# Maximum's products first in a step, and the sums of a step in two halves behind either pair of scores

## The chip, the cores and the metric

One core of one Trainium2 chip runs the whole program. The metric is the device time of one execution in microseconds (us). The kernel before has a median of 1228.82 us over three runs (1225.43 to 1236.83).

## The reference

The reference is two transformer blocks on a sequence of 2048 tokens of width 128, each with causal attention of 16 heads of width 8, a residual, a layer norm, a feed-forward part, a residual and a layer norm:

```
q, k, v = x @ Wq, x @ Wk, x @ Wv          # 16 heads of 8; layer 0 with biases, 4 key groups and rope
scores  = q @ k.T / sqrt(8), causal
probs   = softmax(scores)
x = layernorm(x + (probs @ v) @ Wo + bo)
x = layernorm(x + ffn(x))                 # layer 0: one gelu; layer 1: silu gate and two gelu layers
```

The softmax is over up to 2048 keys and subtracts the row's maximum, which the kernel computes ahead.

## The kernel before

The attention of a layer is done in four quads of four heads (g = 0 to 3). A quad has 36 steps (`STEPS`): the queries are cut into four chunks of 512, and for chunk c there are 4c steps with one full tile of 128 keys and three diagonal steps. The step numbers u at which the chunks begin are 0, 3, 10 and 21 (`STEP0`). Most steps are 512 columns wide; steps 2, 7, 18 and 33 have 256.

The work of a step on each engine:

- PE (`step`, L669 to L694) computes two pairs of score products (`scores`, L632 to L648, line L645), transposed, one pair for two heads; the two products of a pair run in two halves of the rows of the array. They land in ST, a ring of three PSUM banks. A pair may be written when the first exponential of the pair before has freed its bank (`s_exp`).
- ACT takes the exponential of each of the four (L897) into `probs`, which has four slots, so four steps.
- PE multiplies the probabilities of the step two earlier (`LAG` = 2) with the values (`sums`, L650 to L667, line L664): four products in fp32, each in its own quarter of the array's columns and two records each, added into the one bank OT over all steps of a chunk. A column of ones gives the softmax's denominator.
- At the end of a chunk ACT copies OT to memory (`keep_sums`, L876 to L879, line L878); PE may begin the next chunk's sums when that is done (`s_oe`).

The same steps also prepare the maxima of the next quad (in layer starts, of later chunks of the first quad). A "maximum's product" (`max_pair`, L592 to L619, lines L611 and L617 for the causal mask) is queries times keys into one of two pairs of PSUM banks (MX), and DVE reduces it to row maxima (L1042). A quad has 72 of them: 60 with 1024 columns to reduce, 8 with 768 and 4 with 512. PE may write the next when the reduction two before is done (`s_red`). `DONE` and `START_DONE` spread them over the steps by cost: two in most steps, one in steps 2, 7, 18 and 33, three in steps 9, 17, 25 and 35; three or four in the first 14 steps of a layer's first quad; none from step 18 of the last quad on. When a chunk's reductions are complete, DVE makes the row maximum with five small instructions (L1048 to L1058); PE turns it (`max_rows`, L627), ACT copies it (L874, between the second and third exponential of a step), and SP places it by four DMAs (L381) into the rows of the queries, where it takes part in the score product. A quad has four such rows of maxima, one for each chunk; that of chunk 3 is made in step 18 and used from step 21.

GpSimd clears the upper triangle of diagonal tiles (L482) before their sums and copies the values of the next quad (L469). SP also loads the queries and keys of the next quad as scores of this one are done with them. From step 19 of the last quad on, PE does the output stages of finished tiles in `out_stages` (L717, L725, L736), between the sums and the second pair of scores. All waits are written out by hand; each engine works its list in order.

Of the kernel before, what the change touches and what calls it, by code (L numbers as in the profile page):

```python
# [26 lines left out]
CH = 512  # L27
NC = T // CH
TPC = CH // P
NT = T // P  # L30
QUADS = H // 4
# [48 lines left out]
NSTEP = len(STEPS)  # L80
STEP0 = [min(u for u in range(NSTEP) if STEPS[u][0] == c) for c in range(NC)]
LAST = [u for u in range(NSTEP) if u + 1 == NSTEP or STEPS[u + 1][0] != STEPS[u][0]]
WIDTH = [sum(CH - t0 for _, t0, _ in tiles) for _, tiles in STEPS]
DIAG = [u for u in range(NSTEP) if STEPS[u][1][0][0] >= TPC * STEPS[u][0]]
LAG = 2
SLOTS = 4
# [76 lines left out]
def use(L, *what):  # L163
    return NUSE * L + USE[what]
# [12 lines left out]
def program(nc, x_in, xT_in, pack, rows, cos, sin, out):  # L177
    with ExitStack() as ctx:
        def sb(name, shape, dt=F32):
            return ctx.enter_context(nc.sbuf_tensor(name, shape, dt))  # L180

        def psum(name, shape):
            return ctx.enter_context(nc.psum_tensor(name, shape, F32))

        def sem(name):
            return ctx.enter_context(nc.semaphore(name))
# [23 lines left out]
        Vq = sb("Vq", [P, NT, 4, 32])  # L210
        work = sb("work", [P, 8 * 1024])
        probs = work[:, :].rearrange("p (s j n) -> p s j n", s=SLOTS, j=4)
# [29 lines left out]
        OT = psum("OT", [P, 512])  # L242
# [52 lines left out]
        s_vq = sem("s_vq")  # L295
# [6 lines left out]
        s_exp = sem("s_exp")  # L302
        s_tri = sem("s_tri")
        s_pv = sem("s_pv")
        s_oe = sem("s_oe")
# [25 lines left out]
        def q_src(c):  # L331

            return (Qn, c * CH) if c < NC - 1 else (Qr, 0)
# [221 lines left out]
        def _(pe):  # L555
# [36 lines left out]
            def max_pair(L, g, b):  # L592

                n = NMAX * (QUADS * L + g) + b
                c, i, a0, heads, k, width = PAIRS[b]
                Q, at = q_src(c)
                K = Kr if c == NC - 1 else Kn
                if b == 0 or PAIRS[b - 1][0] != c:
                    if c == NC - 1:
                        pe.wait_ge(s_qr, 32 * (QUADS * L + g + 1))  # L600
                    else:
                        pe.wait_ge(s_n[c], 64 * (QUADS * L + g + 1))
                if c == NC - 1 and PAIRS[b - 1][4] != k or b == MAX_END[2]:
                    pe.wait_ge(s_kr[k], 32 * (QUADS * L + g + 1))
                if n >= 2:
                    pe.wait_ge(s_red, n - 1)
                for x in range(heads):
                    dst = [MX[:, 2 * (n % 2) + h, x * width:(x + 1) * width] for h in range(2)]
                    for h in range(2):
                        rows = slice(ROWS * h, ROWS * h + MROW)  # L610
                        mm = pe.matmul(dst[h], Q[rows, a0 + x, at + i * P:at + (i + 1) * P],  # L611
                                       K[rows, a0 + x, k * CH:k * CH + width], start=True, stop=k < c)
                    if k == c:
                        for part, sel in enumerate((ident16, ident_sw)):
                            for h in range(2):
                                rows = slice(ROWS * h, ROWS * (h + 1))
                                mm = pe.matmul(dst[h][:, i * P:(i + 1) * P], sel[rows, :], mask16[rows, part, :],  # L617
                                               start=False, stop=part == 1)
                mm.then_inc(s_max, 1)  # L619
# [12 lines left out]
            def scores(L, g, u, a):  # L632
                G = QUADS * L + g
                c, tiles = STEPS[u]
                Q, at = q_src(c)
                K = Kr if c == NC - 1 else Kn
                if u == STEP0[c] and a == 0:
                    pe.wait_ge(s_mq[c % 2], 64 * (2 * G + c // 2 + 1))
                n = use(L, g, u, 2 * a)
                if n + 1 >= RING:  # L640
                    pe.wait_ge(s_exp, n + 1 - RING + 1)
                for tile, t0, col in tiles:
                    for h in range(2):
                        rows = slice(ROWS * h, ROWS * h + MROW + 3)
                        mm = pe.matmul(ST[:, (n + h) % RING, col:col + CH - t0], K[rows, a, tile * P:(tile + 1) * P],  # L645
                                       Q[rows, a, at + t0:at + CH], start=True, stop=True)
                        if tile == tiles[-1][0]:
                            mm.then_inc(s_st, 1)  # L648

            def sums(L, g, u, new):  # L650

                G = QUADS * L + g
                c, tiles = STEPS[u]
                if u == STEP0[c]:
                    if not (new and c == 0):
                        pe.wait_ge(s_oe, NC * G + c)
                    pe.wait_ge(s_vq, NC * G + c + 1)
                if u in DIAG:
                    pe.wait_ge(s_tri, len(DIAG) * G + DIAG.index(u) + 1)
                else:  # L660
                    pe.wait_ge(s_exp, use(L, g, u, 3) + 1)
                for tile, t0, col in tiles:
                    for j in range(4):
                        mm = pe.matmul(OT[32 * j:32 * j + 32, t0:CH], Vq[:, tile, j, :],  # L664
                                       probs[:, u % SLOTS, j, col:col + CH - t0], start=(tile == 0),
                                       stop=(u in LAST and tile == tiles[-1][0]), skip_group_check=True)
                mm.then_inc(s_pv, 1)  # L667

            def step(L, g, u):  # L669

                more, new = g < QUADS - 1, g == 0 and u < CUT
                done = START_DONE if new else DONE
                first = 0 if u == TURN else done[u]
                count = done[u + 1] - first
                ahead = 1 if u >= TURN else 0

                def max_pairs(part):

                    if more or not ahead:
                        for b in range(first + count * part // 2, first + count * (part + 1) // 2):  # L680
                            max_pair(L, g + ahead, b)

                scores(L, g, u, 0)
                max_pairs(0)
                if rows_of(g, u):
                    max_rows(L, *rows_of(g, u))
                if u >= LAG:
                    sums(L, g, u - LAG, g == 0)
                elif g:
                    sums(L, g - 1, NSTEP + u - LAG, False)  # L690
                max_pairs(1)
                if not more and u >= OUT_STEP:
                    out_stages(L, u - OUT_STEP, EARLY)
                scores(L, g, u, 1)  # L694

            def attention(L):
                for b in range(MAX_END[0] if L else 0, START_DONE[0]):
                    max_pair(L, 0, b)
                    if b == MAX_END[0] + 1:
                        max_rows(L, 0, 0)  # L700
                for g in range(QUADS):
                    for u in range(NSTEP):
                        step(L, g, u)
                for u in range(NSTEP - LAG, NSTEP):
                    sums(L, QUADS - 1, u, False)

            def turn_sums(L, tile):

# [138 lines left out]
        def _(act):  # L847
# [33 lines left out]
            def steps(L, g, first, end):  # L881
                G = QUADS * L + g
                more = g < QUADS - 1
                for u in range(first, end):
                    c = STEPS[u][0]
                    for j in range(4):
                        if j == 2 and rows_of(g, u):
                            keep_rows(L, *rows_of(g, u))
                        if j == 2 and u == STEP0[c] + LAG - 1 and (g or c):
                            keep_sums(L, *((g, c - 1) if c else (g - 1, NC - 1)))  # L890
                        if j == 3 and not more and 0 <= u - OUT_STEP - 1 < EARLY:
                            keep_attention(L, u - OUT_STEP - 1)
                        n = use(L, g, u, j)
                        act.wait_ge(s_st, n + 1)
                        if g or u >= SLOTS:
                            act.wait_ge(s_pv, NSTEP * G + u - SLOTS + 1)
                        act.activation(probs[:, u % SLOTS, j, 0:WIDTH[u]], ST[:, n % RING, 0:WIDTH[u]],  # L897
                                       ACT.Exp).then_inc(s_exp, 1)
# [317 lines left out]
```

## Time and profile before

| | |
|---|---|
| median of three runs | 1228.82 us |
| profiled execution, its own time | 1237.68 us |
| its span, first to last instruction | 1235.9 us |
| busy share of the span: PE, DVE, ACT, GpSimd | 77%, 65%, 58%, 13% |
| mean granted clock of TensorE | 0.923 of 2.4 GHz |

The shares are means over the whole program. The attention fills two stretches, about 58 to 514 us and 592 to 1063 us of the span; what stands between and behind is projections and feed-forward. The page of the profile gives a chain of waits for the whole execution; the timeline gives single instructions, merged where neighbours are alike; the windows give the busy time of each engine in a chosen stretch.

### The profile page before, as it was taken

Reading aid. Unit: us, or ns where it says so; the run is one execution under the profiler, and the core shown is the slowest. Engines: PE = TensorE matmul, PEld = TensorE weight load, DVE = VectorE, ACT = ScalarE, POOL = GpSimd, SP = SyncE. Lnnn points to the kernel's source line nnn. Section 1 sums busy time; section 2 is a strip of 40 time slices with the busy share of each in tenths; the row PEclk is TensorE's granted clock in tenths of the full one; section 3 lists DMA queues with packets and bytes.
Section 4 is the critical chain, followed back from the end, with each engine's and each line's share of the span. In section 5 each row is a group of like instructions: output and inputs, shape, how many; then the busy total and the mean of one; then the engine's idle time right before and its main releaser. Section 6 shows DMA issues by size and latency. Waiting matters only on the chain.

```text
span 1235.9 us, 19301 instructions
## 1 busy us (share of the span) xinstructions
PE 954.4 (77%) x7264; PEld 340.0 (28%) x7264; DVE 806.1 (65%) x1082; ACT 710.7 (58%) x1368; POOL 155.2 (13%) x319
## 2 busy tenths in 40 slices
PE   6577777777777777796777877777777778799996
PEld 3221212222121213363212221212122123344544
DVE  8988788687878862347986777588878753310402
ACT  2145777677777766643345677577767766522321
POOL 2100002012000211221000020002011300100000
PEclk9577999999999989998678798799999989999998
DMA  5640000001000000007100010100001000000000
GB/s 193 213 157 14 28 21 14 27 14 34 14 27 21 14 1 2 1 8 235 34 1 27 14 34 3 37 15 21 14 27 34 2 1 1 1 1 0 18 1 17
DMA packets 38028, 41.42 MB, mean 34 GB/s; under 512 B 4272, under 2 KB 36272, under 8 KB 37808
## 3 DMA queue, kind: packets, MB, share of 16 engines
q1 hardware_dynamic: 36080, 32.79, 8.6%
q10 hardware_dynamic: 1856, 7.42, 1.6%
q8 instruction: 57, 0.93, 0.3%
q14 instruction: 35, 0.29, 0.1%
HBM read 26.16 MB, written 13.63 MB: 32 GB/s over the span
## 4 chain that ended last, share of the span: by engine, by line
PE 68%; DVE 14%; ACT 13%; issue 3%; DMA 1%; POOL 0%; POOLq 0%; SPq 0%; DVEq 0%; ACTq 0%
PE OT L664 22%; PE ST L645 14%; ACT work L897 12%; PE MX L611 11%; DVE maxp L1042 10%; PE ST L831 9%; PE MX L617 2%; PE MX L768 2%; PE MX L717 1%; PE ST L782 1%; PE ST L820 1%; PE ST L627 1%; PE ST L570 1%; PE MX L736 1%; DVE X L1087 1%
## 5 line engine op out<-in xcount | busy, mean ns | idle before, releaser
L897 ACT ACTIVATE work<-ST 128x512 f32<-128x512 f32 (+1 forms) x1152 | 593.3, 572 | 294.0 <-PE ST L645 289.9
L1042 DVE TENSOR_REDUCE maxp<-MX 128x2 f32<-128x1024 f32 (+2 forms) x576 | 654.3, 1163 | 163.7 <-PE MX L617 90.4
L664 PE MATMUL OT<-work,Vq 128*32 128x512 f32 (+3 forms) x2560 | 321.8, 583 | 2.1 <-POOL work L482 2.1
L645 PE MATMUL ST<-Qn,Kn 51*128 51x512 bf16 (+3 forms) x768 | 133.8, 366 | 110.6 <-ACT work L897 110.6
L611 PE MATMUL MX<-Kn,Qn 48*128 48x512 bf16 (+3 forms) x768 | 145.6, 382 | 31.4 <-DVE maxp L1042 23.5
L645 PE MATMUL ST<-Qr,Kr 51*128 51x512 bf16 (+3 forms) x512 | 92.6, 368 | 81.5 <-ACT work L897 81.3
L831 PE MATMUL ST<-work,W 128*128 128x512 f32 x256 | 110.2, 592 | 0.0
L611 PE MATMUL MX<-Kr,Qr 48*128 48x512 bf16 (+3 forms) x512 | 97.2, 385 | 6.9 <-DVE maxp L1042 6.0
L479 POOL TENSOR_TENSOR waited<-mhalf 128x4 f32<-128x4 f32 x96 | 19.1, 199 | 607.9 <-ACT work L897 607.9
L645 PEld LDWEIGHTS ST<-Qn,Kn 51*128 51x128 bf16 x768 | 37.0, 98 | 190.2 <-ACT work L897 157.8
L664 PEld LDWEIGHTS OT<-work,Vq 128*32 128x32 f32 x2560 | 58.7, 113 | 96.3 <-issue 54.6
L611 PEld LDWEIGHTS MX<-Kn,Qn 48*128 48x128 bf16 x768 | 39.5, 98 | 162.8 <-issue 85.4
L482 POOL TENSOR_SCALAR_AFFINE_SELECT work<-work 128x512 f32<-128x512 f32 x128 | 79.9, 636 | 0.3 <-issue 0.2
L1070 DVE TENSOR_TENSOR Y<-MX,R 128x512 f32<-128x512 f32 x4 | 2.8, 689 | 116.7 <-PE MX L768 116.7
L831 PEld LDWEIGHTS ST<-work,W 128*128 128x128 f32 x256 | 48.6, 190 | 60.7 <-issue 60.7
L645 PEld LDWEIGHTS ST<-Qr,Kr 51*128 51x128 bf16 x512 | 24.4, 94 | 138.1 <-ACT work L897 125.5
L617 PE MATMUL MX<-mask,ident 64*128 64x128 bf16 x512 | 60.6, 236 | 0.0
L617 PE MATMUL MX<-mask,ident_sw 64*128 64x128 bf16 x512 | 59.8, 233 | 0.0
L611 PEld LDWEIGHTS MX<-Kr,Qr 48*128 48x128 bf16 x512 | 24.8, 95 | 96.3 <-issue 59.0
L1096 DVE RECIPROCAL rden<-MX 128x16 f32<-128x16 f32 x32 | 8.2, 258 | 66.0 <-PE MX L717 65.9
L953 ACT ACTIVATE work<-ST,W 128x512 f32<-128x512 f32 x16 | 11.0, 687 | 43.9 <-PE ST L831 43.9
L1087 DVE TENSOR_SCALAR X<-Y,mean_var,rstd 128x128 f32<-128x128 f32 x64 | 19.5, 367 | 25.2 <-POOL rstd L531 25.2
(107 smaller groups left out, 653.3 us busy)
## 6 DMA issues: line engine op xcount, KB each, us to landing
Kr<-k_all SPq DMA_DIRECT2D x64, 96.0 KB, 2.4
Qn<-q_all SPq DMA_DIRECT2D x48, 96.0 KB, 2.3
Kn<-k_all SPq DMA_DIRECT2D x48, 96.0 KB, 2.4
W<-pack ACTq DMA_DIRECT2D x1, 3658.0 KB, 15.1
q_all<-O SPq DMA_DIRECT2D x8, 384.0 KB, 2.7
k_all<-O SPq DMA_DIRECT2D x8, 384.0 KB, 3.3
q_all<-O SPq DMA_DIRECT2D x8, 256.0 KB, 3.0
k_all<-O SPq DMA_DIRECT2D x8, 256.0 KB, 3.3
```

The source lines that it names most:

```text
L479: pool.tensor_tensor(waited[:, :], mhalf[:, :], mhalf[:, :], ALU.add)
L482: ins = pool.affine_select(out=p, in_=p, compare_op=ALU.is_ge, fill=0.0, base=0, pattern=[[0, 4], [1, P]], channel_multiplier=-1)
L570: mm = pe.matmul(plain, w("Wq1" if L else "Wq"), xt, start=True, stop=True)
L611: mm = pe.matmul(dst[h], Q[rows, a0 + x, at + i * P:at + (i + 1) * P], K[rows, a0 + x, k * CH:k * CH + width], start=True, stop=k < c)
L617: mm = pe.matmul(dst[h][:, i * P:(i + 1) * P], sel[rows, :], mask16[rows, part, :], start=False, stop=part == 1)
L645: mm = pe.matmul(ST[:, (n + h) % RING, col:col + CH - t0], K[rows, a, tile * P:(tile + 1) * P], Q[rows, a, at + t0:at + CH], start=True, s ...
L664: mm = pe.matmul(OT[32 * j:32 * j + 32, t0:CH], Vq[:, tile, j, :], probs[:, u % SLOTS, j, col:col + CH - t0], start=(tile == 0), stop=(u i ...
L768: mm = pe.matmul(MX[:, c % 2, i * P:(i + 1) * P], hid[:, slot, k, i * P:(i + 1) * P], w(weight, k, D), start=(k == 0), stop=(k == KH - 1))
L831: mm = pe.matmul(half[n % 2], w(weight, k, HID)[:, m * P:(m + 1) * P], hid[:, slot, k, :], start=(k == 0), stop=(k == KH - 1))
L897: act.activation(probs[:, u % SLOTS, j, 0:WIDTH[u]], ST[:, n % RING, 0:WIDTH[u]], ACT.Exp).then_inc(s_exp, 1)
L1042: dve.reduce_max(maxp[:, c % 2, 4 * i:4 * i + 4, k].rearrange("p (a h) -> p h a", h=2) [:, :, a0:a0 + heads], MX[:, 2 * (n % 2):2 * (n % 2 ...
L1087: ins = dve.tensor_scalar(X[:, TPC * c + i, :], Y[:, ln % 2, i, :], mean_var[:, ln % 2, i, 0:1], rstd[:, ln % 2, i:i + 1], ALU.subtract, A ...
```

## The change

In `step`, the first part of the step's maximum's products is issued ahead of the first score pair rather than behind it. The sums of a step are issued in two halves of 256 columns of OT: part 0 at the place where all sums stood, part 1 behind the second score pair. The waits stand in part 0 and the signal that the sums are done (`s_pv`) in part 1. A tile with no column in a half has no product in it. ACT's `keep_sums` moves from ahead of the third exponential of the second step of a chunk to ahead of the first exponential of its third step.

```diff
-            def sums(L, g, u, new):
+            def sums(L, g, u, part):
...
+                if part == 0:
+                    if u == STEP0[c]:
+                        if g or c:
+                            pe.wait_ge(s_oe, NC * G + c)
+                        pe.wait_ge(s_vq, NC * G + c + 1)
+                    if u in DIAG:
+                        pe.wait_ge(s_tri, len(DIAG) * G + DIAG.index(u) + 1)
+                    else:
+                        pe.wait_ge(s_exp, use(L, g, u, 3) + 1)
                 for tile, t0, col in tiles:
+                    n0, n1 = max(t0, part * CH // 2), (part + 1) * CH // 2
                     for j in range(4):
-                        mm = pe.matmul(OT[32 * j:32 * j + 32, t0:CH], Vq[:, tile, j, :],
-                                       probs[:, u % SLOTS, j, col:col + CH - t0], start=(tile == 0),
-                                       stop=(u in LAST and tile == tiles[-1][0]), skip_group_check=True)
-                mm.then_inc(s_pv, 1)
+                        if n0 < n1:
+                            mm = pe.matmul(OT[32 * j:32 * j + 32, n0:n1], Vq[:, tile, j, :],
+                                           probs[:, u % SLOTS, j, col + n0 - t0:col + n1 - t0],
+                                           start=(tile == 0 and part == 0), stop=(u in LAST and tile == tiles[-1][0]),
+                                           skip_group_check=True)
+                if part:
+                    mm.then_inc(s_pv, 1)
...
+                max_pairs(0)
                 scores(L, g, u, 0)
-                max_pairs(0)
                 if rows_of(g, u):
                     max_rows(L, *rows_of(g, u))
-                if u >= LAG:
-                    sums(L, g, u - LAG, g == 0)
-                elif g:
-                    sums(L, g - 1, NSTEP + u - LAG, False)
+                earlier = (g, u - LAG) if u >= LAG else (g - 1, NSTEP + u - LAG)
+                if earlier[0] >= 0:
+                    sums(L, *earlier, 0)
                 max_pairs(1)
                 if not more and u >= OUT_STEP:
                     out_stages(L, u - OUT_STEP, EARLY)
                 scores(L, g, u, 1)
+                if earlier[0] >= 0:
+                    sums(L, *earlier, 1)
...
-                        if j == 2 and u == STEP0[c] + LAG - 1 and (g or c):
+                        if j == 0 and u == STEP0[c] + LAG and (g or c):
                             keep_sums(L, *((g, c - 1) if c else (g - 1, NC - 1)))
```

## Rows read from the trace of the kernel before

**Rows 1.** The page's chain that ended last: shares of the span by engine.

```profile
PE 68%; DVE 14%; ACT 13%; issue 3%; DMA 1%; POOL 0%; POOLq 0%; SPq 0%; DVEq 0%; ACTq 0%
```

**Rows 2.** Waits: engine, line, releaser: us in total, times, longest.

```profile
PE ST L645 <- ACT work L897: 191.9, 286, 0.8
```

**Rows 3.** Timeline, PE, one plain step: start, us, what, idle before.

```profile
330.39 0.39 PE L645 MATMUL ST<-Qn,Kn 51*128 51x512 bf16 x2 [0.69 <-ACT work L897]
330.62 0.38 PE L611 MATMUL MX<-Kr,Qr 48*128 48x512 bf16 x2
330.93 1.07 PE L664 MATMUL OT<-work,Vq 128*32 128x512 f32 x8
331.93 0.39 PE L611 MATMUL MX<-Kr,Qr 48*128 48x512 bf16 x2
332.15 0.38 PE L645 MATMUL ST<-Qn,Kn 51*128 51x512 bf16 x2
333.22 0.39 PE L645 MATMUL ST<-Qn,Kn 51*128 51x512 bf16 x2 [0.69 <-ACT work L897]
```

**Rows 4.** Timeline, ACT, the same stretch.

```profile
329.23 0.60 ACT L878 ACTIVATE O<-OT 128x512 f32<-128x512 f32 x1 [0.16 <-PE OT L664]
329.74 2.16 ACT L897 ACTIVATE work<-ST 128x512 f32<-128x512 f32 x4
332.57 2.16 ACT L897 ACTIVATE work<-ST 128x512 f32<-128x512 f32 x4 [0.67 <-PE ST L645]
```

**Rows 5.** Timeline, DVE: the plain step, and two runs of reductions.

```profile
331.04 2.54 DVE L1042 TENSOR_REDUCE maxp<-MX 128x2 f32<-128x1024 f32 x2 [0.29 <-PE MX L611]
...
322.06 5.86 DVE L1042 TENSOR_REDUCE maxp<-MX 128x2 f32<-128x1024 f32 x5 [0.29 <-PE MX L611]
...
112.61 9.17 DVE L1042 TENSOR_REDUCE maxp<-MX 128x2 f32<-128x1024 f32 x8 [1.18 <-PE MX L611]
```

**Rows 6.** Timeline, PE: sums of 256 columns and the product behind.

```profile
293.65 0.64 PE L664 MATMUL OT<-work,Vq 128*32 128x256 f32 x8
294.22 0.39 PE L611 MATMUL MX<-Kn,Qn 48*128 48x512 bf16 x2
```

**Rows 7.** Windows, exponentials alone: stretch, length, ACT busy (count), clock, DMA.

```profile
121.29:187.74 66.45, 45.69 (x90) 1.00 0.10 29
...
296.84:402.92 106.08, 74.08 (x145) 1.00 0.07 22
...
654.26:729.80 75.54, 45.71 (x89) 0.84 0.09 25
```

**Rows 8.** Lines by form, 296.84 to 402.92: busy us, mean ns, idle before.

```profile
L1042 DVE TENSOR_REDUCE maxp<-MX 128x2 f32<-128x768 f32 x8 | 7.7, 959 | 3.0 <-PE MX L617 3.0
...
L1042 DVE TENSOR_REDUCE maxp<-MX 128x4 f32<-128x512 f32 x4 | 2.8, 693 | 2.2 <-PE MX L617 2.2
```

**Rows 9.** Timeline, DVE, row maximum made in step 18, next reduction.

```profile
349.49 0.22 DVE L1048 TENSOR_REDUCE mx<-maxp 128x16 f32<-128x64 f32 x1
...
350.38 0.18 DVE L1058 TENSOR_TENSOR nmax<-mres,nmax 128x16 bf16<-128x16 f32 x1
352.36 0.69 DVE L1042 TENSOR_REDUCE maxp<-MX 128x4 f32<-128x512 f32 x1 [1.79 <-PE MX L617]
```

**Rows 10.** Timeline, PE, a step with output work: the score pairs.

```profile
1028.06 0.39 PE L645 MATMUL ST<-Qr,Kr 51*128 51x512 bf16 x2 [0.69 <-ACT work L897]
...
1030.29 0.39 PE L645 MATMUL ST<-Qr,Kr 51*128 51x512 bf16 x2
1031.37 0.39 PE L645 MATMUL ST<-Qr,Kr 51*128 51x512 bf16 x2 [0.69 <-ACT work L897]
```

**Rows 11.** Timeline, SP, placing of the row of maxima of chunk 3.

```profile
351.66 2.74 SPq L381 DMA_DIRECT2D Qr<-mrow  x4
```

**Rows 12.** The page's DMA issues: count, KB each, us to landing.

```profile
Qr<-q_all SPq DMA_DIRECT2D x16, 96.0 KB, 2.4
```

**Rows 13.** Timeline, PE, first scores of step 21.

```profile
358.69 0.39 PE L645 MATMUL ST<-Qr,Kr 51*128 51x512 bf16 x2 [0.78 <-ACT work L897]
```

More of the change, by code:

```diff
@@ L648, in scores @@
                             mm.then_inc(s_st, 1)
-            def sums(L, g, u, new):
+            def sums(L, g, u, part):
                 G = QUADS * L + g
                 c, tiles = STEPS[u]
[L654 to L661, printed above, removed]
+                if part == 0:
[7 more added lines that the diff above has]
+                        pe.wait_ge(s_exp, use(L, g, u, 3) + 1)
                 for tile, t0, col in tiles:
+                    n0, n1 = max(t0, part * CH // 2), (part + 1) * CH // 2
                     for j in range(4):
-                        mm = pe.matmul(OT[32 * j:32 * j + 32, t0:CH], Vq[:, tile, j, :],
-                                       probs[:, u % SLOTS, j, col:col + CH - t0], start=(tile == 0),
-                                       stop=(u in LAST and tile == tiles[-1][0]), skip_group_check=True)
-                mm.then_inc(s_pv, 1)
+                        if n0 < n1:
[5 more added lines that the diff above has]
+                    mm.then_inc(s_pv, 1)
             def step(L, g, u):
@@ L704, in attention @@
                 for u in range(NSTEP - LAG, NSTEP):
-                    sums(L, QUADS - 1, u, False)
+                    for part in range(2):
+                        sums(L, QUADS - 1, u, part)
             def turn_sums(L, tile):
```

## The prediction, made before the change was built or timed

> **What bounds the kernel now.** I read four views in this order: the chain of waits, the waits by engine, the timeline of one step on each engine, and the windows of the four quads of a layer. The chain spends 68% of the span on PE, but also 14% on DVE and 13% on ACT [rows 1]: it passes from engine to engine, so no single one is the limit. The longest wait that recurs is PE's first score pair waiting for an exponential, 191.9 us in 286 places, never over 0.8 [rows 2]. It is one wait per step of the attention.
>
> One plain step shows how it comes about [rows 3]. Starts on PE: scores 0 at 330.39, maximum's product at 330.62, sums at 330.93, second maximum's product at 331.93, scores 1 at 332.15, the next step's scores 0 at 333.22. From start to start the pieces take 0.23, 0.31, 1.00 and 0.22, and scores 1 another 0.23: 1.99 of a step of 2.83. The other 0.84 lies between scores 1 and the next scores 0. The bank ring has three places, so a score pair needs the first exponential of the pair before it. Scores 1 start at 332.15, ACT begins at 332.57 [rows 4], and PE goes on at 333.22: a loop of 1.07 from one score pair to the next. Before scores 1 that loop lies under 1.76 us of PE work; before scores 0 nothing lies in it. So the step is PE's row of work plus one bare loop. ACT has its four exponentials done in 2.16 [rows 4], DVE its two reductions in 2.54, idle 0.29 [rows 5].
>
> **The change, part by part.** *The order.* After it each half step is maximum's product, score pair, half of the sums. Between two score pairs PE then has half the sums and a maximum's product, both times, and either loop of 1.07 lies under it. What limits a half step is the longest of three: PE, the loop, DVE.
>
> *PE's half.* A product 0.22, a score pair 0.23, the way into the sums 0.09 (0.31 less 0.22 [rows 3]), half the sums. Of the half the trace has the exact shape: eight records of 256 columns, 293.65 to the next product at 294.22, 0.57 [rows 6]. Sum 1.11, a step 2.22, against 1.99 now: the split costs PE 0.23, since what a group costs beside its columns is paid twice. The 2048 records it adds need no other price; they are in the 0.57. This 0.23 lies in idle time of 0.84.
>
> *The loop.* 1.07 a half, 2.14 a step; ACT 2.16. *DVE.* Reductions that find their products ready run five in 5.86 or eight in 9.17 [rows 5], 1.17 or 1.15 each; I take 1.16, 2.32 a step. So DVE becomes the bound of a plain step, with PE 0.10 behind it and ACT 0.16: from 2.83 to 2.32. PE's products now stand ahead of the scores and wait for the reduction two before. That holds the scores behind them, but a product is issued one whole reduction before DVE wants it, so at DVE's pace ACT loses nothing.
>
> *One quad of 36 steps*, from 106.08 [rows 7]. DVE's own work: 60 full reductions by 1.16, 69.6; eight of 768 columns, 7.7; four of 512, 2.8 [rows 8]; four chains that make the row maximum, 1.07 from 349.49 to the end of the last at 350.56 and some 0.03 to get in [rows 9], 4.4. Sum 84.5. To this the places where DVE must stay idle:
> - Step 18, where PE waits for the maximum's chain and DVE then for PE: 1.79 now [rows 9]. Half of the sums goes out from in front of the next product: 1.3.
> - Four steps with one product and 256 columns: PE needs about 1.8 (two score pairs by half of 0.23, two halves of sums by 0.66, a product 0.22), DVE 1.16: 0.6 each, 2.4.
> - Keeping the sums moves from the middle of one step to the head of the next on ACT, because the second half comes last in the step. It stands behind two exponentials; PE's next sums wait for it. With scores 1 at 0, the exponentials run from 0.42 to about 1.5, keeping takes 0.60 [rows 4], and PE gets its sums at 2.11 rather than 1.41. Behind PE's wait stand a maximum's product and scores 1; behind ACT's stand the next exponentials. I take 0.65 for each, four a quad, 2.6; below it is nothing if DVE's two waiting products cover it, above it is 1.2, if the 0.51 that ACT spends (329.23 to 329.74 [rows 4]) comes on top.
> - A step with a row of maxima puts one more activation between the second and third exponential; the loop behind it becomes longer by some 0.35, four times, 1.4.
>
> Sum 84.5 + 7.7 = 92.2, a gain of 13.9 a quad or 0.386 a step. Steps with products at this pace: 22 of the first quad, 36, 36, and 18 of the last, twice: 224, worth 86.5. The 14 first steps of a layer's first quad have three or four products each and run at DVE's pace already: nothing, and no loss, as DVE stays the bound there.
>
> *The last quad's steps with output work* have 3.31: scores 0 at 1028.06, scores 1 at 1030.29, scores 0 at 1031.37 [rows 10]. Half of the sums (0.43 of the 1.09) goes into the second gap, which stays at the loop's 1.08 as half the sums with their way in, behind scores 1, is only 0.89. Gain 0.42 in 13 steps of each layer, 11 in all.
>
> *Other queues.* GpSimd's clearing of the diagonal tiles is hidden by the step that lies between a tile's last exponential and its sums, now and after; a plain step loses 0.5, and where the clearing had no more to spare, PE would wait up to that in 12 steps a quad. Its copies of the values wait for the signal of the sums, half a step later than now, and are wanted many steps on. On SP the row of maxima of chunk 3 is the tight one: issued from 351.66 for 2.74 [rows 11], landing 2.4 behind the last if it is like a load of queries [rows 12], so about 356.8, against scores at 358.69 [rows 13]. Steps 18 to 20 shrink by about 1.2: 0.7 is left. Nothing, up to 0.5 in each of 8 places if it lands late.
>
> Sum: 86.5 + 11 = 97.5 off the profiled execution's 1237.7, 1140. That execution lies 8.9 above the median of 1228.8; the same loss from the median gives 1131. I say **1134**, as the stalls were counted one by one and some will fall on the same steps.
>
> **A rule against the change.** A change from row tiles to column tiles costs 0.09 going in, and 0.14 of each group is not for columns (0.57 for 256, 1.00 for 512) [rows 3, 6]. The Trainium skill, TensorEngine Tiling (Array Packing), Key Properties, says that changing the tiling mode drains the engine; the change makes two more such switches in a step. By that rule the split costs at least a drain on either side, and the rows give it as the 0.23, too little to decide.
>
> **The rivals.**
> 1. *The engines hold each other up more than counted*: with PE at 2.22, ACT at 2.16 and DVE at 2.32, any stall of one is not made good, and only half of the gain comes. 97.5 / 2: 1189 on the profiled time, 1180 on the median. For it: three engines within 7%, and eight stalls a quad. Against: the products give DVE two reductions of cover. Chance 0.24.
> 2. *The stalls are covered and the clock holds.* Of the same 22 steps the layer 1 quad took 75.54 at a clock of 0.84, the layer 0 quad 66.45 at 1.00 [rows 7]: 9 us are the clock's. If PE's shorter idle times spare these, and DVE's waiting products cover half of what the keeping and the rows of maxima were priced at (2.6 + 1.4 a quad, 25 in 224 steps): 1134 - 9 - 12 = 1113. The Trainium skill, TensorE: Matmul & The Clock Gate, HAM oscillation, says that idle gaps between bursts of products bring the clock down; here a quad with 0.84 idle in every plain step was granted 1.00 [rows 7], so the trace bears it out for no gap of the plain steps. Chance 0.12.
> 3. *Nothing comes of it*: the score pairs still wait a whole step's worth, since a half's loop turns out longer than 1.07 (it would have to be 1.4). Both ends of the loop are read at one place only, but the trace repeats it. 1225. Chance 0.06.
> 4. *Slower*: half the sums cost nearly what the whole cost. Place: the second group of each step, between scores 1 and the next product. If 256 columns took 1.00, PE would need 1.99 + 0.09 + 1.00 = 3.08, 0.25 over today's step, in 224 steps 56: about 1285. It decides from a half of 0.92 on. Against it stands the 0.57 of the same shape. Chance 0.04.
> The change could also do less than it says in the four steps a quad whose 256 columns lie wholly in the second half; that is within the 2.4 above.
>
> **How the numbers follow.** Forecast 0.54, with a range of its own from 1112 to 1160 (the keeping between 0 and 1.2, the late row, the clock's 9 either way). The range must leave out no more than 2 in 10: 1104 to 1194 takes in the forecast, rival 2 and most of rival 1, and leaves out rivals 3 and 4 and tails. Within 1% is about what a measurement can tell from no change. Faster by over 1%: forecast, rivals 1 and 2, less a small tail, 0.88; within: 0.07; slower: 0.05.
>
> **What would show it.** Plain steps of about 2.32 in place of 2.83; PE's wait for the exponential down from 191.9 to under 60; DVE's reductions in long runs without idle time, DVE's share of the chain well up; the sums with 4608 records, 256-column groups at 0.57; a new wait of PE's sums for the kept sums of ACT, 0.5 to 0.7 in some 30 places; output steps near 2.89. Wrong if plain steps stay over 2.6, if a half of the sums takes over 0.7, or if PE waits more for DVE than DVE's cadence of 1.16 allows.

## The result, and the profile after

The changed kernel takes 1103.7 us (median of four runs, 1101.2 to 1105.9) against 1232.8 for the kernel before in the same measurement (1225.4 to 1243.4): a ratio of 0.8946, with a 95% interval from 0.8871 to 0.9021. The forecast of 1134 had the direction and most of the mechanism; the time lies 0.3 below the low end of the range. The profiled execution after took 1105.85, its span 1104.1. Of the runs of the kernel before that go with the experiments below, one of 1249.6 was in a slower state and is left out of their medians.

The page of the changed kernel, busy shares and the chain by engine, which answers to [rows 1]:

```profile
PE 965.3 (87%) x9312; PEld 388.1 (35%) x9312; DVE 788.6 (71%) x1082; ACT 709.4 (64%) x1368; POOL 155.0 (14%) x319
...
PE 59%; DVE 29%; ACT 6%; issue 4%; DMA 1%; POOL 0%; POOLq 0%; SPq 0%; DVEq 0%; ACTq 0%
```

ACT's share of the chain fell from 13% to 6%, DVE's rose from 14% to 29%. PE's own waits in the changed kernel (engine, line, releaser: us, times, longest):

```profile
PE MX L611 <- DVE maxp L1049: 50.4, 92, 2.2
PE ST L627 <- DVE nmax L1065: 23.0, 13, 2.0
PE OT L667 <- ACT O L885: 12.9, 22, 0.8
...
PE ST L645 <- ACT work L904: 4.1, 10, 0.8
```

The wait of the first scores for an exponential, 191.9 before [rows 2], is 4.1. What is late next is DVE (50.4, where it was 29.5), and the sums that wait for the kept sums (12.9), which is new. A plain step on PE, which answers to [rows 3], and a run of reductions on DVE in the same steps, which answers to [rows 5]:

```profile
330.01 0.39 PE L611 MATMUL MX<-Kn,Qn 48*128 48x512 bf16 x2
330.23 0.38 PE L645 MATMUL ST<-Qr,Kr 51*128 51x512 bf16 x2
330.54 0.64 PE L667 MATMUL OT<-work,Vq 128*32 128x256 f32 x8
331.12 0.39 PE L611 MATMUL MX<-Kn,Qn 48*128 48x512 bf16 x2
331.34 0.38 PE L645 MATMUL ST<-Qr,Kr 51*128 51x512 bf16 x2
331.65 0.64 PE L667 MATMUL OT<-work,Vq 128*32 128x256 f32 x8
332.22 0.39 PE L611 MATMUL MX<-Kn,Qn 48*128 48x512 bf16 x2
```

```profile
324.59 12.19 DVE L1049 TENSOR_REDUCE maxp<-MX 128x2 f32<-128x1024 f32 x11
...
341.65 3.48 DVE L1049 TENSOR_REDUCE maxp<-MX 128x2 f32<-128x1024 f32 x3
```

From 330.01 to 332.22 a step is 2.21 where it was 2.83. PE has no idle entry; each half is 0.22 + 0.31 + 0.57 as worked out. The run of eleven cannot simply be divided by its count: the view merges into it two shorter reductions, of 0.69 and 0.96. In the run of three all have 1024 columns; the last takes its full 1.22, so the starts lie 1.13 apart. That is less than the 1.16 that the prediction gave DVE, and 2.26 in a step, 0.04 more than PE needs.

### The profile page after: what moved, and what is told of

Its sections match the earlier page's. It is cut to its first block, busy times and chain, and to the rows that moved or that the text cites. A ratio compares the mean times of both kernels' runs of the same rounds, so it can differ in the third digit from the quotient of the medians.

```text
span 1104.1 us, 23428 instructions
## 1 busy us (share of the span) xinstructions
PE 965.3 (87%) x9312; PEld 388.1 (35%) x9312; DVE 788.6 (71%) x1082; ACT 709.4 (64%) x1368; POOL 155.0 (14%) x319
## 4 chain that ended last, share of the span: by engine, by line
PE 59%; DVE 29%; ACT 6%; issue 4%; DMA 1%; POOL 0%; POOLq 0%; SPq 0%; DVEq 0%; ACTq 0%
DVE maxp L1049 23%; PE OT L667 17%; PE MX L611 10%; PE ST L838 10%; PE ST L645 9%; ACT work L904 4%; PE MX L617 2%; PE MX L775 2%; PE MX L724 2%; PE ST L789 1%; ACT O L885 1%; PE ST L827 1%; PE ST L627 1%; PE ST L570 1%; PE MX L743 1%
## 5 line engine op out<-in xcount | busy, mean ns | idle before, releaser
L1049 DVE TENSOR_REDUCE maxp<-MX 128x2 f32<-128x1024 f32 (+2 forms) x576 | 636.5, 1161 | 66.1 <-PE MX L617 46.2
L667 PE MATMUL OT<-work,Vq 128*32 128x256 f32 (+1 forms) x4608 | 360.8, 390 | 14.1 <-ACT O L885 12.9
L667 PEld LDWEIGHTS OT<-work,Vq 128*32 128x32 f32 x4608 | 97.7, 110 | 167.3 <-issue 130.4
L645 PE MATMUL ST<-Qn,Kn 51*128 51x512 bf16 (+3 forms) x768 | 131.3, 359 | 4.6 <-ACT work L904 2.1
L617 PE MATMUL MX<-mask,ident_sw 64*128 64x128 bf16 x512 | 57.9, 227 | 0.0
L960 ACT ACTIVATE work<-ST,W 128x512 f32<-128x512 f32 x16 | 11.0, 688 | 43.9 <-PE ST L838 43.9
L957 ACT ACTIVATE work<-ST,W 128x512 f32<-128x512 f32 x16 | 11.0, 688 | 42.3 <-PE ST L838 42.3
```

Source lines behind the costliest of these rows:

```text
L667: mm = pe.matmul(OT[32 * j:32 * j + 32, n0:n1], Vq[:, tile, j, :], probs[:, u % SLOTS, j, col + n0 - t0:col + n1 - t0], start=(tile == 0 a ...
L1049: dve.reduce_max(maxp[:, c % 2, 4 * i:4 * i + 4, k].rearrange("p (a h) -> p h a", h=2) [:, :, a0:a0 + heads], MX[:, 2 * (n % 2):2 * (n % 2 ...
```

## The experiments

Each is told as its edit, what was put down before it ran, the measurement, and what follows. Medians are of four runs, except where said. The runs were made in three sets, each on a chip of its own; the kernel before, run beside each set, had 1233.1, 1235.3 and 1234.7. Of the lengths of steps and quads, each is the time from the first exponential of one to the first of the next.

**Products first alone.** Only the order changes; the sums are whole, in their old place. The edit is against the kernel before.

```diff
+                max_pairs(0)
                 scores(L, g, u, 0)
-                max_pairs(0)
```

> The kernel before with the maximum's product ahead of the first scores, sums whole in their old place. Theory A (each half step is limited by the longest of PE, the loop of 1.07 and DVE): from scores 0 to scores 1 PE has 0.23 + 1.09 + 0.22 = 1.54, from scores 1 to scores 0 only 0.45, so the loop's 1.07: a plain step of 2.61, 0.22 under before, some 49 us in 224 steps, output steps unchanged at 3.31: about 1180. Rival B (the sums behind the second scores are what does it, the order alone gives nothing because the wait only moves): plain step 2.83, 1225 to 1235. On the first 14 steps of a layer's first quad, 62.8 and 62.4 before and 57.0 and 57.9 after: if the order of the products gave that, they are under 59 here; if the halves gave it, they stay at 62.

1180.9, ratio 0.9574 [0.9496, 0.9652]. A plain step on PE, sums to sums:

```profile
370.34 1.07 PE L664 MATMUL OT<-work,Vq 128*32 128x512 f32 x8
371.34 0.39 PE L611 MATMUL MX<-Kn,Qn 48*128 48x512 bf16 x2
371.57 0.38 PE L645 MATMUL ST<-Qr,Kr 51*128 51x512 bf16 x2
371.79 0.38 PE L611 MATMUL MX<-Kn,Qn 48*128 48x512 bf16 x2
372.63 0.39 PE L645 MATMUL ST<-Qr,Kr 51*128 51x512 bf16 x2 [0.47 <-ACT work L897]
372.95 0.64 PE L664 MATMUL OT<-work,Vq 128*32 128x512 f32 x4
```

2.61, as theory A had it: from scores 1 (371.57) to scores 0 (372.63) lies the loop of 1.06, now with one product under it, the rest of it bare. The first 14 steps of the two layers took 62.8 and 63.8, where they had 62.8 and 62.4: the order alone gives nothing there.

**Halves alone.** The changed kernel with the product put back behind the first scores.

```diff
-                max_pairs(0)
                 scores(L, g, u, 0)
+                max_pairs(0)
```

> The changed kernel with the maximum's product back behind the first scores: only the halves of the sums and the move of the keeping. Theory A: from scores 1 to scores 0 PE has 0.23 + 0.66 = 0.89, so the loop's 1.07; from scores 0 to scores 1 0.23 + 0.31 + 0.57 + 0.22 = 1.33: a plain step of 2.40, output steps 2.89 as in the changed kernel, in all about 1140 to 1150. Rival B (the two parts only work together): plain step 2.83 and 1225 or more. First 14 steps: under 59 if the halves gave their gain, at 62 if the order did.

1142.0, ratio 0.9249 [0.9184, 0.9314]. On PE:

```profile
363.00 0.39 PE L645 MATMUL ST<-Qr,Kr 51*128 51x512 bf16 x2
...
364.34 0.38 PE L645 MATMUL ST<-Qr,Kr 51*128 51x512 bf16 x2
364.65 0.64 PE L667 MATMUL OT<-work,Vq 128*32 128x256 f32 x8
365.41 0.39 PE L645 MATMUL ST<-Qr,Kr 51*128 51x512 bf16 x2
```

From scores 0 to scores 1 1.34, from scores 1 to scores 0 1.07: a step of 2.41, again theory A. Half the sums (with their way in 0.88) are not quite as long as the loop. The first 14 steps: 60.6 and 60.3, a part of what the two together gave.

**Both halves in the old place.** Products first, the two halves one behind the other, and the keeping of the sums back in its old place. The edit is against the changed kernel.

```diff
                 if earlier[0] >= 0:
-                    sums(L, *earlier, 0)
+                    for part in range(2):
+                        sums(L, *earlier, part)
...
                 scores(L, g, u, 1)
-                if earlier[0] >= 0:
-                    sums(L, *earlier, 1)
...
-                        if j == 0 and u == STEP0[c] + LAG and (g or c):
+                        if j == 2 and u == STEP0[c] + LAG - 1 and (g or c):
```

> Maximum's products first and the sums in two halves, but both halves in the old place of the sums. Against the kernel with products first and whole sums this has only the price of the split, and it lies on the path. Theory A: a group costs 0.14 beside its columns, the way in (0.09) is paid once here, so 0.14 more a step: plain step 2.75, some 30 us over that kernel, about 1210. Rival C (the price of a half lies in the change between row and column tiles, so two halves together cost nothing): plain step 2.61 and the same time as that kernel.

1174.6, ratio 0.9514 [0.9433, 0.9595]: no more than products first with whole sums. The sums and the product behind them:

```profile
369.73 1.07 PE L667 MATMUL OT<-work,Vq 128*32 128x256 f32 x16
370.74 0.39 PE L611 MATMUL MX<-Kn,Qn 48*128 48x512 bf16 x2
```

Sixteen records in 1.01 where eight took 1.00: a second group straight behind the first costs 0.01. Theory A fell on this and rival C holds. What a group costs beside its columns, 0.09 in and 0.14 more, is the price of coming from row tiles and going back, not of the group. The type changes from bf16 to fp32 and back at the same two places, and no run here parts the one from the other. The Trainium skill, TensorEngine Tiling (Array Packing), Key Properties, says that changing the tiling mode drains the engine; the trace agrees with that, with about 0.23 for going in and back.

**PE kept busy in step 18 of the kernel before.** Fourteen products that nobody uses, into the bank that the row of maxima is about to fill, while PE waits for the maximum of chunk 3.

```diff
                 n = use(L, g, c)
-                pe.wait_ge(s_nmax, NC * (QUADS * L + g) + c + 1)
                 if n >= RING:
                     pe.wait_ge(s_exp, n - RING + 1)
+                if c == 3:
+                    for _ in range(14):
+                        pe.matmul(ST[:, n % RING, 0:2 * P], ident16[:, :], mask16[:, :, :].rearrange("p a n -> p (a n)"),
+                                  start=True, stop=True)
+                pe.wait_ge(s_nmax, NC * (QUADS * L + g) + c + 1)
```

> The kernel before with 14 products of 256 columns (about 1.5 us at the full clock) that nobody uses, issued by PE in step 18 of each quad while it waits some 2 us for the maximum of chunk 3. Theory D (PE's stall there is what lets the clock fall to 0.5 for several steps in some quads, which made the quads of before with equal work last 106 to 115 us): the granted clock stays at 1.00 in steps 18 to 23, the quads with equal work agree within 1 us of each other at 106, and the median falls by 10 to 20 us, to 1212 to 1222. Rival E (the clock falls for another reason): the episodes of 0.5 are still there and the time is 1225 to 1240, or more by what the products add where the clock is low.

1212.3, ratio 0.9821 [0.9755, 0.9887]: more work, and some 21 less time. Windows of steps 18 to 23 and of the whole of layer 1's second quad, exponentials alone (stretch, length, ACT busy and count, clock, DMA), in the kernel before:

```profile
784.38:810.10 25.72, 12.15 (x26) 0.67 0.12 33
729.80:845.07 115.27, 74.09 (x145) 0.90 0.07 20
```

and with the busy wait:

```profile
773.41:792.72 19.31, 12.15 (x26) 1.00 0.14 43
720.14:827.66 107.52, 74.08 (x145) 0.98 0.07 22
```

The six steps go from 25.7 to 19.3 at a clock of 1.00 for 0.67, with the same work in them. Steps 18 to 35 now take 54.2 in every quad with products; before they took 54.3 to 63.4. Theory D holds for what follows step 18: with its wait of 2.05 left idle, the clock fell to 0.50 there in six of the eight quads, for 3 to 24 us; with the wait filled it fell in none. The quads do not agree within 1 us, though: the second quad of each layer still takes 107.5 where the third takes 106.0, with a mean clock of 0.97 ahead of step 18. There the clock falls in steps 4 and 5; in the kernel before it also fell near step 10 of four quads. These short falls do not follow the wait of step 18, and their cause is open.

**The same in the changed kernel.** The same edit.

> The changed kernel with the same 14 unused products in PE's wait of step 18. Theory D (the clock): step 18 is 4.8 in all quads instead of up to 6.9, some 7 us in all: 1095 to 1099. Rival E (the changed kernel has no clock loss left): 1102 to 1106. Against the kernel before with the same products, at 1212, it gives the change's gain without the clock: 113 to 117 by theory D.

1097.8, ratio 0.8885 [0.8848, 0.8923]; 5.9 under the changed kernel. Its four quads with equal work take 92.17 to 92.19, where those of the changed kernel took 92.18 to 93.67. So the changed kernel still had 6 us of it, where the kernel before had some 21.

**The two parts with the clock held.** Products first alone, and halves alone, with the busy wait (both edits as above).

> Products first, sums whole, and the 14 unused products in PE's wait of step 18, to be set against the kernel before with the same products (1212): the order's gain without the clock. From the quads of the run without them, whose undisturbed stretches sum to 98.6 a quad against 106.0: 7.4 in 6.2 quads, 46: theory A 1164 to 1168. If the order's gain were partly the clock's: 1175 or more.

> Halves of the sums only, and the unused products in step 18: the halves' gain without the clock. Undisturbed stretches of the run without them sum to 95.5 a quad against 106.0: 10.5 in 6.2 quads, 65, output steps 11, first steps 4: theory A 1130 to 1136. Both parts alone would then give 46 + 80, and together 114 (1212 to 1098): less than the sum, because together PE and not the loop is the limit.

1167.5 and 1129.9. From 1212.3 the order alone gives 44.8, the halves alone 82.4, both 114.5, less than the 127.2 of the single parts. Part of that is PE: the two savings in a plain step, 0.22 and 0.42, would leave 2.19, and together the step ends not with the loop (2.14) but with PE (2.22), which makes some 7 us in 224 steps. The rest was not looked into.

**Half the reduction.** DVE reduces the first half of each product's columns, so that the maximum is over half of the keys. One run.

```diff
-                                   .rearrange("p h (a n) -> p h a n", a=heads), AX_X).then_inc(s_red, 1)
+                                   .rearrange("p h (a n) -> p h a n", a=heads)[:, :, :, 0:width // 2],
+                                   AX_X).then_inc(s_red, 1)
```

> The changed kernel with DVE reducing only the first half of the columns of each maximum's product (the maximum is then over half of the keys). Theory A (plain steps are at PE's 2.22 and DVE just keeps pace; the first 14 steps of a layer's first quad are at DVE's pace): plain steps stay at 2.16 to 2.22, the first 14 steps go from 57 to under 48. Rival G (DVE sets the plain step): plain steps fall below 2.16. Rival H (the first 14 steps are held by the row maxima and their placing, not by the reductions): they stay over 54.

1027.9. Plain steps stay where they were, with DVE idle in each of them. PE and DVE of this kernel:

```profile
312.76 0.39 PE L611 MATMUL MX<-Kn,Qn 48*128 48x512 bf16 x2
...
314.98 0.39 PE L611 MATMUL MX<-Kn,Qn 48*128 48x512 bf16 x2
```

```profile
314.30 0.69 DVE L1049 TENSOR_REDUCE maxp<-MX 128x2 f32<-128x512 f32 x1 [0.41 <-PE MX L611]
```

2.22 a step: PE sets the plain step, not DVE (theory A against G). The first 14 steps of the two layers fall to 41.6 and 41.0: those are mostly DVE's (against H). But the undisturbed quad falls too, from 92.2 to 87.7: in step 18, where PE waits for the chain (3.7 for 4.76), in steps 9, 25 and 35 with three products, and in steps 4, 22 and 28. So DVE, 0.04 slower than PE in each plain step, still holds PE up where its arrears come due.

**Whole sums in a chunk's last step.** Then ACT can keep them where it did, and the next chunk's sums find them kept.

```diff
                     n0, n1 = max(t0, part * CH // 2), (part + 1) * CH // 2
+                    if u in LAST:
+                        n0, n1 = (t0, CH) if part == 0 else (0, 0)
...
-                if part:
+                if part == (0 if u in LAST else 1):
...
-                        if j == 0 and u == STEP0[c] + LAG and (g or c):
+                        if j == 2 and u == STEP0[c] + LAG - 1 and (g or c):
```

> The changed kernel, but the sums of the last step of each chunk are made whole in the first place, so that ACT can keep them before the third exponential, as before. Theory A (the wait of PE's sums for the kept sums, 12.9 us in 22 places and up to 22 on the weight loads, with the delay of the exponentials behind the keeping, is a loss on the path): the steps at a chunk's start lose 0.3 to 0.6 each, 30 places, 1090 to 1097 against the changed kernel's 1103.7. Rival B (the whole sums bring back 0.39 of bare loop in that step and it comes to the same): 1101 to 1106.

1106.1, ratio 0.8947 [0.8902, 0.8991]: nothing gained, as rival B had it, but not for its reason. The steps at the chunks' starts are shorter (steps 1, 2 and 4 of a quad 2.57, 2.33, 2.69 for 2.62, 2.62, 3.08), and step 18 is longer in seven of the eight quads than with the clock held (4.4 to 6.3 for 4.76, or 3.97 in a last quad). With the busy wait added:

> The changed kernel with whole sums in a chunk's last step and the unused products in step 18. The run without them had the steps at the chunks' starts shorter (2.57, 2.33, 2.69 for 2.62, 2.62, 3.08) but lost the same by a lower clock in step 18 of nearly every quad (5.6 to 6.3 for 4.76). If that is all, 90.8 a quad and 1087 to 1092. If the whole sums cost what they save: 1096 to 1099, as the changed kernel with the unused products.

1092.1, ratio 0.8851 [0.8809, 0.8893], quads of 90.8 for 92.2. The saving is real, 5.7 against the changed kernel with the same busy wait, and the clock had taken it back: this kernel loses 14.0 by it, where the changed kernel lost 5.9.

**The turn one step earlier.** The next quad's products begin in step 17, and the row of maxima of chunk 3 stays in step 18.

```diff
-TURN = STEP0[3] - 3
+TURN = STEP0[3] - 4
...
-           min(u for u in range(NSTEP) if DONE[u] >= MAX_END[2]) + 2: (0, 2), TURN: (0, 3)}
+           min(u for u in range(NSTEP) if DONE[u] >= MAX_END[2]) + 2: (0, 2), TURN + 1: (0, 3)}
```

> The changed kernel with the turn to the next quad's maxima one step earlier (step 17) while the row of maxima of chunk 3 stays in step 18: the last products of a chunk then stand one step ahead of their row, and PE has work while DVE makes the maximum. Theory D (PE's wait of 2.04 in step 18 is bare, and lets the clock fall in some quads): step 18 goes from 4.76 to under 3.0, the clock stays at 1.00 in steps 18 to 20 of all quads, 8 quads by 1.5 to 2 and some 6 us for the clock, 1082 to 1090. Rival F (the wait only moves, to the same chain one step earlier or to the scores of step 21 for the placed row): 1100 to 1106.

1095.9, ratio 0.8867 [0.8828, 0.8906]. The wait of 2.04 for the maximum is gone; what is left ahead of the row in step 18 is this:

```profile
311.88 0.33 PE L627 MATMUL ST<-ident,nmax 128*12 128x128 bf16 x3 [0.29 <-ACT work L904]
```

Steps 18 to 35 take 45.77 in every quad with products, so the clock no longer tells them apart. But the quads only fall from 92.2 to 90.9, not by 2: step 18 is 2.0 shorter (2.77 for 4.76), while steps 16 and 21 are 0.8 and 0.6 longer (3.14 and 3.03 for 2.34 and 2.40), as the products are dealt out over other steps. The output work of the last quads also begins one step earlier, as `OUT_STEP` follows `TURN`; those quads fall by more, to 91.8 from the 94.2 of the changed kernel with the clock held. Theory D held for the wait and the clock, rival F for a good part of the time.

**Both together.**

> The changed kernel with both the turn one step earlier and whole sums in a chunk's last step, the two versions that took something off. If they add: quads of 89.6 to 90, 1086 to 1091. If the wait that the earlier turn left in steps 16 and 20 takes the place of the saving: 1094 to 1097, as with the earlier turn alone.

1090.3 (1089.5 to 1096.2), ratio 0.8851 [0.8807, 0.8896], quads of 90.2. They add only in part. It is the shortest time of the kernels here that reduce all columns, though not told apart from the 1092.1 above, and none of its runs overlaps with those of the changed kernel (from 1101.2 up); in the ratios, which carry the spread of the kernel before, the intervals do overlap.

## Why the prediction was right or wrong

The profiled executions differ by 1237.7 - 1105.9 = 131.8. By the steps of the sum:

- **The plain step: right in the mechanism, wrong in what bounds it.** The loop of 1.07 was the wait, and each part alone gave the step that the loop sets (2.61 and 2.41). PE's half of 1.11 was met to 0.01. The step that failed is "DVE becomes the bound of a plain step", 2.32: a reduction that finds its product ready follows the last after 1.13, not 1.16, which makes 2.26, and the step took PE's 2.22, also with half the reduction. DVE's 0.04 more does not show in the step itself, as two products may stand ready; it shows later, as 3.7 us that PE waits for DVE in steps 4, 9, 22, 28 and 35 of a quad. I had divided whole runs by their count [rows 5], which counts the last reduction of a run at its full length and takes every product of the run for ready.
- **The quad of 36 steps: 92.2 forecast, 92.18 measured, partly by luck.** The window of one quad (stretch, length, busy time and count of PE, its weight loads, DVE, ACT and GpSimd, clock, DMA):

```profile
268.05:360.23 92.18, 83.10 (x1044) 29.35 (x1047) 83.06 (x93) 77.84 (x153) 12.85 (x33) 1.00 0.09 26
```

  DVE's own work is 83.1 for 84.5, and its idle time 9.1 for 7.7: two errors of 1.4 that cancel. Plain steps came out 0.10 shorter than forecast, and the steps around rows of maxima and kept sums longer, which no run took apart place by place. DVE's idle time in step 18 was 1.36 for 1.3. The keeping in the changed kernel, on ACT and then on PE:

```profile
280.93 0.60 ACT L885 ACTIVATE O<-OT 128x512 f32<-128x512 f32 x1
...
281.58 0.64 PE L667 MATMUL OT<-work,Vq 128*32 128x256 f32 x8 [0.54 <-ACT O L885]
```

  The new wait stands where it was said, with 0.54, and the exponentials behind the keeping come later too: step 4, which ends there, took 3.08, and 2.68 with whole sums in the chunk's last step and the busy wait. At a clock of 1.00 the 224 steps are 87.4 shorter, for the 86.5 of the sum: with the busy wait the stretches of a layer's four quads take 66.4, 106.0, 106.0 and 51.7 before (the second put at the length of the third, as the clock fell in it), and 56.9, 92.2, 92.2 and 45.1 after.
- **The output steps: right.** 2.89 forecast, 2.88 measured; in all 12.8 (steps 18 to 35 of the last quad 54.88 and 48.48 in the two kernels with the busy wait, two layers) for 11:

```profile
906.40 0.39 PE L645 MATMUL ST<-Qr,Kr 51*128 51x512 bf16 x2
...
908.21 0.39 PE L645 MATMUL ST<-Qr,Kr 51*128 51x512 bf16 x2
...
909.28 0.39 PE L645 MATMUL ST<-Qr,Kr 51*128 51x512 bf16 x2
```

- **The first 14 steps: wrong.** "Run at DVE's pace already: nothing" was the step that failed. They went from 62.8 and 62.4 to 57.0 and 57.9, 10.3 in all. They are mostly DVE's, as halving the reduction shows, but DVE was not busy throughout: the third run of [rows 5] begins with 1.18 idle, and that row was read for its cadence only. DVE's waits in the second of these stretches, before:

```profile
DVE maxp L1042 <- PE MX L611: 5.9, 7, 1.8
DVE maxp L1042 <- PE MX L617: 1.8, 3, 0.9
```

  and after:

```profile
DVE maxp L1049 <- PE MX L611: 3.5, 6, 1.0
DVE maxp L1049 <- PE MX L617: 0.3, 1, 0.3
```

  7.7 became 3.8, most of the 4.5 there. A higher clock is not the reason: it was 0.73 and 0.76 in these stretches before, and 0.73 and 0.70 after. What made DVE wait stays open. Products that stood behind scores waiting for an exponential would be a reason, but with products first alone PE has no such wait left there, and DVE still waits 9.9 in the second stretch; with halves alone it waits 5.4 and some 2 us are gained. So it takes the halves, and most comes only with both. The size is rough: with the busy wait in step 18, which comes later than these steps, the first stretch of the kernel before took 66.9 at a clock of 0.59, 4.1 more than without.
- **The clock: mis-sized, and in the wrong case.** The sum left it out and rival 2 had it at 9. The kernel before loses some 21 by it (1233.1 to 1212.3 with the busy wait) and the changed kernel 5.9: some 15 of the 129 between the medians. The row for it was there, 75.54 against 66.45 at 0.84 [rows 7], but only one pair of quads was compared; of the eight quads of before, six were longer than the same steps with the busy wait. Rival 2 was right that the change would spare much of it. Its reason, PE's shorter idle times, is not shown: the wait in step 18 is as long as before (2.05 and 2.04), and with whole sums in the chunks' last steps, where the steps ahead of it are shorter still (steps 0 to 17 of a quad 43.9 for 45.1), the loss is back at 14.0. Products first alone lose 13.4 and halves alone 12.1. No run here settles what decides it.
- **Rivals 1, 3 and 4** did not come. The engines do hold each other up around rows and kept sums, and the quad's sum had that in it.

Of the 131.8: 87.4 the steps with products, 12.8 the output steps, 10.3 the first steps, some 25, what is left, the clock in these two executions, less 3 in the stretches ahead of the two attentions. The two terms that the sum set at nothing, about 10 and 15 to 25, are why the time lies below the range; the wrong bound of the plain step hardly moved it.

## What to carry to other kernels

Where a chain of waits passes from engine to engine, look for the loop that returns to the same engine, and for how much of that engine's own work lies under each pass of it: work already there, dealt out evenly between the passes, hides the loop at no cost but that of the cut. Compare all stretches that have the same work before making the sum; where they differ, the granted clock is a term of its own, and a wait on PE can cost more behind it than in itself. Take the pace of an engine from the starts of records of one shape that find their input ready; a merged line can mix shapes, and its length holds the last record in full. A stretch bound by one engine is bound only for as long as that engine shows no idle time in it.

## What was not expected of the hardware

A group of four column-tiled products straight behind another of its kind cost 0.01 beyond its columns; between row-tiled products it cost 0.23. Reductions of 1024 columns whose rows last 1.22 us follow one another after 1.13. And 1.7 us of products that nobody uses, in each of the eight quads, made the kernel before some 21 us faster.
